# Masked attention in eight heads: every second step's mask written by VectorE into the score banks

## What was changed

In heads 1 to 7, VectorE writes the mask times its step, two key tiles at once, into the score bank of every odd step ahead of its scores; the score matmuls then add onto what is there, and the two mask matmuls of the step are left out. VectorE does this one step ahead, behind the first slot's job, when the exponential two steps before has read the bank. GpSimd makes the low halves of all steps; before, VectorE made every fourth in these heads.

```diff
     def pool_step(h, s):
-        return h == 0 or s % 4 != 1
+        return True
+
+    def seeded(n):
+
+        return n >= ST and n % 2 == 1
+
+    def seeds(n):
+        return sum(seeded(k) for k in range(n + 1))
...
+            def seed(n):
+
+                b, pair = n % ST // MP, n % MP
+                dve.wait_ge(exp_done, n - 1)
+                v.tensor_scalar(scores_ps[n % 2][:, :, :], mask_T[:, 2 * pair:2 * pair + 2, b * QB:(b + 1) * QB],
+                                MASK_STEP, None, ALU.mult).then_inc(mask_seeded, 1)
...
                     drains(4 * n)
+                    if n + 1 < H * ST and seeded(n + 1):
+                        seed(n + 1)
                     if last:
                         last_head(s)
...
+                if a == 0 and seeded(n):
+                    pe.wait_ge(mask_seeded, seeds(n))
...
-                m.matmul(dst, kA(par)[:, k], qA(par)[:, q], start=True, stop=False)
-                m.matmul(dst, kB(par)[0:65, k], qB(par)[0:65, q], start=False, stop=False)
-                last = m.matmul(dst, mask_id[:, :], mask_T[:, t, q], start=False, stop=True)
+                m.matmul(dst, kA(par)[:, k], qA(par)[:, q], start=not seeded(n), stop=False,
+                         skip_group_check=seeded(n))
+                last = m.matmul(dst, kB(par)[0:65, k], qB(par)[0:65, q], start=False, stop=seeded(n),
+                                skip_group_check=seeded(n))
+                if not seeded(n):
+                    last = m.matmul(dst, mask_id[:, :], mask_T[:, t, q], start=False, stop=True)
```

More of the change, by code:

```diff
@@ L294, in adj_preln_kernel @@
         scores_ready = sem("scores_ready")
+        mask_seeded = sem("mask_seeded")
         exp_done = sem("exp_done")
```

## The computation

```python
h = relu(layernorm(x))                       # x: 2048 x 256, adj: 2048 x 2048 of 0 and 1
adj1 = maximum(adj, eye)
q, k, v = (einsum('nd,hdk->hnk', h, W) for W in (Wqs, Wks, Wvs))      # 8 heads, 64 wide
scores = einsum('hqk,hmk->hqm', q, k) * 64 ** -0.5
scores = scores + 0.01 * eye - 1e16 * (1.0 - adj1)
x = x + einsum('hqm,hmk,hko->qo', softmax(scores), v, Wo)
h = relu(layernorm(x))
deg = adj.sum(axis=1); dis = (deg + 1e-8) ** -0.5
x = x + ((dis[:, None] * adj * dis[None, :]) @ h) @ W1.T + b1
```

## Baseline

| | |
|---|---|
| median of 3 runs | 928.04 us (925.55 to 929.46) |
| profiled execution, its span | 929.24 us, 927.4 us |
| busy over the span: PE, DVE, ACT, POOL | 91%, 68%, 66%, 49% |
| busy in 380 to 480 us: PE, DVE, ACT, POOL | 98.71, 72.47, 74.24, 58.07 us |
| granted TensorE clock in 380 to 480 us | 1.00 of full speed |
| DVE's waits for L983 before L714, in total | 124.6 us |
| PE weight loads of L983, waits for DVE, in total | 43.5 us |
| ACT's waits for L1019 before L525, in total | 174.8 us |

### Profiler output for the unedited kernel

How to read it: one execution, slowest core, us unless ns; L and a number is a source line. 1 busy time by engine, 2 the same in 40 slices (tenths; PEclk the granted TensorE clock), 3 DMA queues, 4 the chain that set the end, 5 groups by cost and what they waited for, 6 DMA issues and landing times.

```text
span 927.4 us, 23922 instructions
## 1 busy us (share of the span) xinstructions
PE 845.8 (91%) x10084; PEld 516.9 (56%) x10084; DVE 626.3 (68%) x1595; ACT 615.7 (66%) x617; POOL 455.2 (49%) x226
## 2 busy tenths in 40 slices
PE   2648999699999999999999999999999997987998
PEld 2324556365655565556656655655565655764455
DVE  7756874566677767766777776677667784677512
ACT  5568975477777767766877776677678875763310
POOL 0004565375555555555655565466556566772200
PEclk9779999899999999999999999999999998999999
DMA  9694413333523433433335334333435340000002
GB/s 294 229 347 164 147 69 82 99 119 108 142 95 115 127 104 116 135 111 106 130 119 135 104 125 126 103 115 115 127 104 177 116 137 1 2 2 1 1 23 69
DMA packets 42283, 105.26 MB, mean 113 GB/s; under 512 B 11328, under 2 KB 18368, under 8 KB 40128
## 3 DMA queue, kind: packets, MB, share of 16 engines
q1 hardware_dynamic: 42144, 103.73, 35.3%
q10 hardware_dynamic: 32, 0.00, 0.0%
HBM read 82.18 MB, written 10.49 MB: 100 GB/s over the span
## 4 chain that ended last, share of the span: by engine, by line
PE 69%; DVE 16%; ACT 7%; issue 4%; DMA 3%; SPq 1%; ACTq 0%; POOL 0%; DVEq 0%
PE aux_ps L983 10%; PE scores_ps L1019 9%; PE scores_ps L1018 9%; PE scores_ps L1017 9%; DVE junk L714 6%; PE acc_ps L1040 5%; PE acc_ps L1036 5%; PE acc_ps L1038 5%; PE aux_ps L956 4%; PE aux_ps L966 2%; DVE work L845 2%; PE scores_ps L1124 2%; PE aux_ps L1083 2%; ACT work L525 2%; PE scores_ps L1143 1%
## 5 line engine op out<-in xcount | busy, mean ns | idle before, releaser
L449 POOL TENSOR_TENSOR work<-work 128x1024 f16<-128x1024 f32 x200 | 431.6, 2159 | 383.5 <-ACT work L532 383.4
L714 DVE CUSTOM_DVE_ANT_0 junk<-aux_ps,mask_row 128x512 bf16<-128x512 f32 x464 | 300.8, 687 | 126.3 <-PE aux_ps L983 118.8
L525 ACT ACTIVATE work<-scores_ps 128x1024 f32<-128x1024 f32 x256 | 261.7, 1022 | 182.9 <-PE scores_ps L1019 174.8
L532 ACT ACTIVATE work<-work 128x1024 f16<-128x1024 f32 x256 | 270.5, 1057 | 23.2
L1040 PE MATMUL acc_ps<-values,work 128*128 128x65 f16 x2048 | 221.4, 196 | 0.0
L1036 PE MATMUL acc_ps<-values,work 128*128 128x65 f16 x2048 | 220.4, 193 | 0.0
L1038 PE MATMUL acc_ps<-values,work 128*128 128x64 f16 x2048 | 220.4, 193 | 0.0
L1036 PEld LDWEIGHTS acc_ps<-values,work 128*128 128x128 f16 x2048 | 192.9, 99 | 31.5 <-issue 0.8
L1038 PEld LDWEIGHTS acc_ps<-values,work 128*128 128x128 f16 x2048 | 190.6, 97 | 34.0 <-issue 0.8
L1017 PE MATMUL scores_ps<-packs 128*128 128x512 f16 x512 | 194.6, 380 | 8.4 <-DMA packs<-c_turned 8.4
L1018 PE MATMUL scores_ps<-packs 65*128 65x512 f16 x512 | 195.9, 383 | 0.0
(11 more groups left out here) (131 smaller groups left out, 655.9 us busy)
## 6 DMA issues: line engine op xcount, KB each, us to landing
mask_row<-mask_rows SPq DMA_DIRECT2D x112, 512.0 KB, 3.3
heads_out<-in_adj_dram SPq DMA_DIRECT2D x16, 1024.0 KB, 6.2
packs<-split_hi SPq DMA_DIRECT2D x56, 128.0 KB, 2.3
mask_rows<-packs SPq DMA_DIRECT2D x12, 512.0 KB, 2.9
packs<-split_lo SPq DMA_DIRECT2D x28, 128.0 KB, 2.3
work<-in_x_dram SPq DMA_DIRECT2D x4, 512.0 KB, 5.5
mask_rows<-mask_row SPq DMA_DIRECT2D x4, 512.0 KB, 5.7
packs<-in_x_dram SPq DMA_DIRECT2D x1, 2048.0 KB, 10.9
```

The costliest lines, as they stand in the source:

```text
L449: g.tensor_tensor(prob_lo(n), prob(n), prob_hi(n), ALU.subtract).then_inc(lo_pool, 1)
L525: a.activation(prob(n), sc_flat(n), ACT.Exp).then_inc(exp_done, 1)
L532: a.activation(prob_hi(n), prob(n), ACT.Copy).then_inc(hi_done, 1)
L714: v.tensor_tensor_reduce(out=junk[:, c * QB:(c + 1) * QB], in0=aux_ps[:, c, :], in1=rows[:, quarter * QB:(quarter + 1) * QB], scale=1.0, s ...
```

## Expected

The prediction took TensorE to bound heads 1 to 7, busy 98 to 99 of every 100 us. Its sum was 928 - 49 + 38 = 917 us, 8 times in 10 between 895 and 940 us.

## Measured

New time over old: 1.0161, so slower.

| | before | after |
|---|---|---|
| median | 928.75 us (925.55 to 929.51) | 943.35 us (940.20 to 945.28) |
| profiled execution, its span | 929.24 us, 927.4 us | 940.20 us, 938.4 us |
| ratio to the kernel before | | 1.0161 (1.0123 to 1.0198) |

The kernel became slower, by 14.6 us, where I had forecast 11 us faster.

What follows compares the result with a forecast made beforehand.

Steps and rivals of the forecast that it cites:

- Saved on TensorE: Heads 1 to 7: two mask matmuls fewer in each of 112 steps, 224 x 0.22 = 49 us off TensorE.
- 38 us given back by late seeds: Seeded steps behind a first-slot max job: TensorE stands about 1.0 us in 0.39 x 99 = 39 steps, 38 us.
- the 1.0 forecast: TensorE's stand per late seed: seed lands near 3.7 us into the step, bank wanted at 2.45 or 2.9 us.
- Other seeds come in time: Seeds not behind a first-slot max job were to be done when TensorE wants the bank, with no loss.
- Lost and gained waits at the aux banks taken as equal: Aux banks: waits lost and gained were taken as equal, so they add nothing to the 917 us.
- GpSimd and VectorE as engines stay below TensorE: Heads 1 to 7: VectorE rises to about 85%, below TensorE; GpSimd's 2.16 us stays below a step of about 2.6 us.
- The way I had named for a slower kernel: Seeds push back reductions behind them; half of 112 seeds 1.2 us late, 67 us, 946 us; slower by over 0.5%: 0.19.

## Afterwards

### Why the prediction was wrong

The forecast was 49 us saved on TensorE, 38 us given back by seeds that come late, and so 917 us. A seed is VectorE's write of the mask into a score bank, which the scores of an odd step then wait for. The four slots of a step hold jobs of the next head: mostly max jobs, in which TensorE fills the two PSUM banks of `aux_ps` (the aux banks) and VectorE reduces them to row maxima, and a few projections and value jobs.

The main cause of the slower kernel: VectorE works in program order, and its seeds stood behind the first-slot job of the step before. TensorE stood 58 us in total ahead of the seeded scores, more than the 49 us of mask matmuls that the change took from it. 43 of the 58 us came in the 39 steps with a job in that slot. With nothing but the seed moved ahead of that job the 43 us went to 0.3, and the kernel took 903.1 us instead of 943.4 us, 0.974 of the kernel before. The Trainium skill calls VectorE, ScalarE and GpSimd strict FIFO (Perfetto Trace Analysis, "Tensor Engine Instruction (MATMUL, LD_WEIGHTS)"); this trace agrees, with VectorE idle for 1.81 us ahead of a reduction whose data had yet to come, while the bank of the seed behind it was already free for part of that time.

Even in that order the seeds bring only 21 of the 49 us: with GpSimd making all low halves (the fp16 remainders of the probabilities) and no seeds the kernel took 923.8 us. Of the rest, 15 us are standing that the exchange did not remove, and TensorE's waits at the aux banks grew by 15 us.

Point by point:

- **Saved on TensorE: 49 us forecast, 49 measured.** 224 mask matmuls are gone, each cost 0.218 us to the next start, and TensorE was the engine that bounds the loop. Right.
- **38 us given back by late seeds: the step that failed.** The mechanism, a seed behind the first-slot job, was right; the term was mis-sized by 20 us, as the seeds took back 58. The 35 steps behind a max job lost 32.3 us, 0.92 each, close to the 1.0 forecast. Three things were missing:
  - Four first-slot jobs were value jobs, not max jobs. Their drain is two operations of 1.23 us, and TensorE stood 2.72 us each time, 10.9 us in all.
  - "Other seeds come in time" was false: of the 61 with an empty first slot, up to step 231, 15 came 0.17 to 2.07 us late, and the group lost 7.0 us. Most of the 15 stood behind a job in the last slot of two steps before, which VectorE was still draining.
  - In the last head VectorE has work of its own. One seed stood behind two mask restores and the split of the output weights (4.81, 2.61 and 3.02 us), and TensorE waited over 7 us for it (timeline of the changed kernel: start, duration, engine, instruction, idle before it):

```profile
761.31 4.81 DVE L820 TENSOR_SCALAR mask_T<-mask_T 128x2048 bf16<-128x2048 bf16 x2
...
768.68 3.02 DVE L842 SCALAR_TENSOR_TENSOR mask_row<-wqk,mask_row 128x1024 f16<-128x1024 f32 x1
771.63 1.22 DVE L859 TENSOR_SCALAR scores_ps<-mask_T 128x1024 f32<-128x1024 bf16 x1
...
772.99 0.59 PE L1036 MATMUL scores_ps<-packs 128*128 128x512 f16 x1 [7.16 <-DVE scores_ps L859]
```

- **Lost and gained waits at the aux banks taken as equal.** They were not, to the change's advantage: between steps 33 and 231 the distances ahead of the max and projection matmuls hold 9.7 us of waiting, against 14.2 us before. Without seeds they hold 5.2 us: taking the subtractions from VectorE gains 9 us, and the seeds take half of it back. With the seed moved ahead it was 20.4 us, so the two waits trade with each other, but not one for one.
- **Not in the sum: TensorE's clock.** TensorE stood for 2.07 or 2.72 us in five places, each time for a seed behind a value job. In three of the five the granted clock then fell from its upper level, 2.4 GHz, to the lower, 1.2 GHz, for 3.4 us. Score matmuls then followed each other after 0.43 us, and each fall lost 1.6 us of matmul time beside the standing itself: 5 us. The kernel before had no such fall between 186 and 768 us.
- **Not in the sum: the last head.** GpSimd with all low halves makes the end 4.0 us longer even with no seeds (194.2 us from step 224 to the last matmul, 190.2 before). In that stretch the clock was at its lower level three times for 6.8 us with no seeds, and before for 6.8 and 3.4 us; how much of the 4.0 us is the clock, no run separates.
- **GpSimd and VectorE as engines stay below TensorE.** Right from 180 to 680 us, and not enough: VectorE, at 78 to 82 us in each 100 against TensorE's 89 to 94, had room for the seeds, but not at the moment each was needed. From 680 to 780 us, where the last head begins, both stood at 86.

Put together: 928.75 - 49 + 58 - 4.5 + 5 + 4 = 942 us, against 943.35. The last term is an approximation, as part of the last head's loss is a further fall of the clock. That the sum meets the median so closely is partly luck: its terms come from one profiled execution of each kernel, and these differ by 11.0 us, not by 14.6. From step 38 on they differ by 13.0 us, near the 13.5 us of the terms; the stretch ahead of it happened to be 2.1 us shorter in the changed kernel's.

The way I had named for a slower kernel was seeds that push back the reductions behind them, until half of the 112 arrive 1.2 us late: 67 us, and 946 us in all. Its size came out nearly so, as 54 seeds were late by over 0.1 us, 57 us together, but its mechanism did not. Of the 54, 37 stood behind a first-slot job and the others behind other jobs or the last head's own work, by up to 7 us. They did not make each other late: with seeds only behind empty first slots those lost 6.7 us, and 7.0 with all 112. That 946 us was near is luck.

What one late seed behind a value job looks like, from the timeline of the changed kernel (start, duration, engine, instruction, idle before it):

```profile
338.48 1.23 DVE L700 TENSOR_SCALAR values<-aux_ps 128x1024 f16<-128x1024 f32 x1 [2.96 <-PE aux_ps L983]
...
339.81 1.23 DVE L702 SCALAR_TENSOR_TENSOR values<-aux_ps,values 128x1024 f16<-128x1024 f32 x1
...
340.95 1.22 DVE L859 TENSOR_SCALAR scores_ps<-mask_T 128x1024 f32<-128x1024 bf16 x1
...
342.32 0.38 PE L1036 MATMUL scores_ps<-packs 128*128 128x512 f16 x1 [2.56 <-DVE scores_ps L859]
...
343.43 0.63 PE L1036 MATMUL scores_ps<-packs 128*128 128x512 f16 x1
343.86 0.63 PE L1038 MATMUL scores_ps<-packs 65*128 65x512 f16 x1
```

and its stretches (the columns behind the length are busy us and instructions of PE, PEld, DVE, ACT and POOL, then the granted clock, DMA share and GB/s):

```profile
338.00:342.90 4.90, 2.34 (x43) 1.60 (x40) 3.59 (x3) 2.08 (x2) 2.19 (x2) 1.00 0.01 5
342.90:346.30 3.40, 3.40 (x31) 2.04 (x29) 1.31 (x4) 1.69 (x2) 0.53 (x1) 0.50 0.02 5
346.30:350.00 3.70, 3.10 (x35) 1.64 (x34) 2.97 (x8) 2.41 (x3) 2.13 (x1) 1.00 0.18 44
```

TensorE stands for 2.56 us until 342.32, and then runs from 342.90 at half the clock, with 0.43 us from one score matmul to the next.

### What to carry to other kernels

Work moved from a full engine to one with room pays only if it is done when the full engine asks for it: work out when the helper comes to it in its own program order, behind every kind of job that can stand there, and not only the common one. Put the short operation with a deadline ahead of the long one whose inputs are not there yet; here that exchange alone was worth 40 us. Where the places of jobs are planned, list for each the job that stands ahead, its duration, and the special work of the last stage.

### What the runs showed of the hardware

Two kinds of VectorE operation behaved differently beside a busy GpSimd: the mask restores, from SBUF to SBUF, took longer, and the seeds, from SBUF into PSUM, did not. Timeline of the changed kernel in the last head:

```profile
812.38 1.21 DVE L859 TENSOR_SCALAR scores_ps<-mask_T 128x1024 f32<-128x1024 bf16 x1
812.64 2.13 POOL L457 TENSOR_TENSOR work<-work 128x1024 f16<-128x1024 f32 x1
...
813.49 1.83 DVE L820 TENSOR_SCALAR mask_T<-mask_T 128x2048 bf16<-128x2048 bf16 x1
```
```profile
830.48 0.68 DVE L820 TENSOR_SCALAR mask_T<-mask_T 128x2048 bf16<-128x2048 bf16 x1
```

The restore at 813.49 ends at 815.32, 0.55 us after GpSimd's subtraction ended at 814.77; the one at 830.48, with GpSimd idle, takes 0.68 us. Over its 16 executions the restore took 958 ns on average before, 1032 ns with all low halves on GpSimd and no seeds, and 1311 ns with the change. The seed stayed between 1199 and 1229 ns in all 112 executions. The Trainium skill (SBUF — State Buffer, "Who interferes with whom") describes a port pair that VectorE, in the modes that use two ports, shares with GpSimd, and which the one that issues first holds for its whole instruction. This trace agrees, in that the restore ends 0.55 us after GpSimd's instruction, about its own time of 0.68 us; which mode it ran in, no run here shows.
